# Half 1's bias rows ahead of half 0's network, and half 0's centring behind a memset

### What is the reference?

```python
fmap = lambda t: jax.nn.elu(t) + 1.0
for i in range(NUM_BLOCKS):              # 8
    residual = x
    Q = fmap(x @ Wq[i] + bq[i])
    K = fmap(x @ Wk[i] + bk[i])
    value = x @ Wv[i] + bv[i]
    KV = jnp.einsum('nsh,nsh->nh', K, value)
    Ksum = jnp.sum(K, axis=1)
    Z = 1.0 / (Q * Ksum[:, None, :] + EPS_ATTN)
    V = Q * KV[:, None, :] * Z
    attn_out = gelu(V @ Wo[i] + bo[i])
    x = _ln(attn_out + residual, ln1_s[i], ln1_b[i])
    residual = x
    h = gelu(x @ W1[i] + b1[i])
    ff_out = gelu(h @ W2[i] + b2[i])
    x = _ln(ff_out + residual, ln2_s[i], ln2_b[i])
```

### What does the change do?

Half 1's `biases` move in TensorE's order from behind the second network product of half 0 to right behind half 0's transposes. `biases` waits for two earlier events in place of the denominator: bank 2 for the key maps (`f_ke`), bank 0 for the query map, which has a semaphore of its own now (`f_qd`). This holds for both halves. On VectorE half 0's first centring is issued behind a wait for the variance and a small memset, as half 1's is already, and its product with the root comes ahead of half 1's query maps. `f_qd` takes the place of `p_keyb`, whose event is counted on `p_hot` instead, with the two waits for it raised by one.

```diff
             def queries(h, s, less):
                 own.after(less)
-                return own.mark(V.scalar_tensor_tensor(z(h, 11), ps[h][:, 0, :], col(V_BQ, s), z(h, 4), ALU.add, ALU.max))
-
-            def denominator(h, summed, q_done):
-                own.after(max(summed, q_done))
+                V.scalar_tensor_tensor(z(h, 11), ps[h][:, 0, :], col(V_BQ, s), z(h, 4), ALU.add, ALU.max
+                                       ).then_inc(S_["f_qd"], 1)
+
+            def denominator(l, h, summed):
+                dve.wait_ge(S_["f_qd"], l * 2 + (h + 1))
+                own.after(summed)
...
                 summed = key_sums(0, k_done)
-                denominator(0, summed, queries(0, s, less))
+                queries(0, s, less)
+                denominator(l, 0, summed)
...
                 moments(0, own.n)
-                centred = centred_rows(l, 0, 0)
-                q_done = queries(1, s, queries_less(l, 1))
-                scale(l, 0, 0, centred)
-                denominator(1, key_sums(1, keys(l, 1)), q_done)
+                scale(l, 0, 0, centred_after_root(l, 0, 0))
+                queries(1, s, queries_less(l, 1))
+                denominator(l, 1, key_sums(1, keys(l, 1)))
...
             def biases(l, h, s):
 
-                pe.wait_ge(S_["f_den"], l * 2 + (h + 1))
+                pe.wait_ge(S_["f_ke"], l * 2 + (h + 1))
+                bias_rows(h, 2, 1, s)
+                pe.wait_ge(S_["f_qd"], l * 2 + (h + 1))
                 bias_rows(h, 0, 0, s, range(TILES // 2))
-                bias_rows(h, 2, 1, s)
...
                 turns(l, 0, 0)
+                biases(l, 1, s)
                 scaled(l, 0, 0)
-                for c in range(2):
+                for c in range(3):
                     ffn_in(l, 0, s, c)
-                biases(l, 1, s)
-                ffn_in(l, 0, s, 2)
                 attn_out(l, 1, s)
```

More of the change, by code:

```diff
@@ L302, in network @@
         names = """ld_rb p_rb p_pool p_own ld_const ld_ids ld_x ld_rows0 ld_rows ld_a1 ld_a ld_b ld_cat ld_d ld_gv ld_e ld_f0 ld_f1 ld_g ld_h st_out
-            dve k_mem p_mm p_mmc p_keyb p_hot
+            dve k_mem p_mm p_mmc p_hot
             p_gw
@@ L308, in network @@
             e_xl e_w e_hid e_hi e_lo e_acc e_accc e_accd e_gx e_p1 e_p1c e_p2 e_p2c e_sum e_g1 e_g1c e_g2 e_gw e_gl e_ge e_out
-            f_q f_k f_v f_ke f_qe f_ln f_den f_ratio f_u f_o f_og f_tr f_x f_y f_ft f_w1 f_h f_w2 f_w2g
+            f_q f_k f_v f_ke f_qe f_ln f_qd f_den f_ratio f_u f_o f_og f_tr f_x f_y f_ft f_w1 f_h f_w2 f_w2g
             g_res g_tr g_xf
@@ L663, in _ @@
             copy(batch_cols[:, :, :].rearrange("p a b -> p (a b)"), ps[0][:, 2, 0:3 * B], "p_mmc")
-            act.wait_ge(S_["p_keyb"], 1)
+            act.wait_ge(S_["p_hot"], 5)
             for h in HALVES:
@@ L994, in _ @@
             dve.wait_ge(S_["p_mmc"], PREP["rope"])
-            V.tensor_scalar(key_bias[:, :], vmask[:, 0:QUAD:HD], rope_bias[:, 1:2], None, ALU.mult).then_inc(S_["p_keyb"], 1)
+            V.tensor_scalar(key_bias[:, :], vmask[:, 0:QUAD:HD], rope_bias[:, 1:2], None, ALU.mult).then_inc(S_["p_hot"], 1)
             for h in HALVES:
@@ L1923, in leaf_output @@
                 if n == 0:
-                    pe.wait_ge(S_["p_hot"], 5)
+                    pe.wait_ge(S_["p_hot"], 6)
                 for h in HALVES:
```

### What does the profiler show before the change?

The page is one execution under the profiler, slowest core; times in us unless marked ns, Lnnn a source line. Parts: engine busy times, 40 slices in busy tenths (PEclk is TensorE's granted clock), DMA queues, the critical chain, the costliest instruction groups (busy, mean ns, idle before and its releaser), DMA issues.

```text
span 629.3 us, 9476 instructions
## 1 busy us (share of the span) xinstructions
PE 572.5 (91%) x3262; PEld 409.3 (65%) x3276; DVE 432.4 (69%) x1041; ACT 337.4 (54%) x554; POOL 118.7 (19%) x98
## 2 busy tenths in 40 slices
PE   9677899999978989989897989899899998899997
PEld 4566677888854646555473746565477887477887
DVE  4899536577488677675758586676756577598954
ACT  4074234344435676565766575665744444298742
POOL 0320240232200120113111221111011663100000
PEclk9989999999999999999999999999999999799999
DMA  4123803630005001010101000010000000000001
GB/s 108 53 60 71 251 4 110 140 72 1 1 0 168 0 11 42 1 52 1 50 0 50 0 20 31 0 50 0 2 1 1 1 0 1 0 2 0 2 1 35
DMA packets 43995, 21.90 MB, mean 35 GB/s; under 512 B 14704, under 2 KB 41067, under 8 KB 43958
## 3 DMA queue, kind: packets, MB, share of 16 engines
q1 hardware_dynamic: 43958, 21.42, 12.9%
HBM read 20.82 MB, written 0.52 MB: 34 GB/s over the span
## 4 chain that ended last, share of the span: by engine, by line
PE 72%; DVE 20%; ACT 4%; issue 4%; POOL 0%; DVEq 0%; POOLq 0%
PE ps L1783 10%; PE ps L1703 9%; PE ps L1789 9%; PE ps L1685 9%; PE ps L1914 5%; PE ps L1940 4%; PE ps L1740 3%; PE ps L1761 3%; PE ps L1436 3%; PE ps L1947 2%; PE ps L1769 2%; ACT cf L641 2%; PE ps L1429 2%; DVE zr L1184 2%; PE ps L1599 1%
## 5 line engine op out<-in xcount | busy, mean ns | idle before, releaser
L736 ACT ACTIVATE zr<-ps 128x512 fp32r<-128x512 f32 x96 | 57.4, 598 | 81.3 <-PE ps L1685 77.8
L1184 DVE SCALAR_TENSOR_TENSOR zr<-ps,zr 128x512 fp32r<-128x512 f32 x96 | 64.6, 689 | 49.2 <-ACT zr L736 48.8
L541 POOL TENSOR_TENSOR rstd<-mv,minus_half 128x4 f32<-128x4 f32 x34 | 42.9, 1261 | 267.9 <-DVE mv L937 267.9
L1789 PEld LDWEIGHTS ps<-wl,z 128*128 128x128 f32 x512 | 64.1, 192 | 17.5 <-issue 9.6
L1783 PE MATMUL ps<-cf,wl 128*128 128x512 f32 x128 | 65.3, 612 | 6.9 <-ACT cf L641 6.9
L1789 PE MATMUL ps<-wl,z 128*128 128x128 f32 x512 | 68.4, 276 | 0.0
L808 ACT ACTIVATE z<-ps,vl 128x512 f32<-128x512 f32 x64 | 43.0, 687 | 25.8 <-PE ps L1783 25.7
L1703 PE MATMUL ps<-zr 128*128 128x512 f32 x144 | 47.5, 412 | 8.1 <-DVE zr L1184 7.8
L1436 PE MATMUL ps<-filler 128*128 128x512 bf16 x195 | 50.6, 398 | 1.8 <-POOL filler L530 0.9
L1740 PE MATMUL ps<-cf,wl 128*128 128x512 f32 x96 | 44.6, 600 | 6.1 <-ACT cf L641 6.1
L1685 PE MATMUL ps<-zr 128*128 128x512 f32 x144 | 45.6, 398 | 1.5 <-DVE zr L1112 1.5
(11 more groups left out here) (267 smaller groups left out, 1168.2 us busy)
## 6 DMA issues: line engine op xcount, KB each, us to landing
wl<-in_L_attn_W SPq DMA_DIRECT2D x16, 256.0 KB
big<-in_L_cond_weight SPq DMA_DIRECT2D x32, 64.0 KB, 1.8
arena<-in_L_cond_expert_wi SPq DMA_DIRECT2D x1, 1024.0 KB, 7.1
arena<-in_L_cond_expert_wo SPq DMA_DIRECT2D x4, 256.0 KB, 8.0
big<-in_L_ffn_q_w SPq DMA_DIRECT2D x2, 512.0 KB, 5.3
big<-in_L_ffn_k_w SPq DMA_DIRECT2D x2, 512.0 KB, 7.4
tree_v<-in_L_ffn_v_w SPq DMA_DIRECT2D x2, 512.0 KB, 6.9
arena<-in_L_cond_share_wi SPq DMA_DIRECT2D x1, 768.0 KB, 6.9
```

What stands on the lines that cost most here:

```text
L541: nc.gpsimd.tensor_tensor(rstd[:, half, :], mv[:, half, :, 1], minus_half[:, :], ALU.pow).then_inc(S_["rstd"], 1)
L736: nc.scalar.activation(hidden_part(h, n, 0), ps[h][:, n % 2, :], ACT.Relu).then_inc(S_[k + "_hi"], 1)
L1184: V.scalar_tensor_tensor(hidden_part(h, n, 1), ps[h][:, n % 2, :], 0.0, hidden_part(h, n, 0), ALU.max, ALU.subtract).then_inc(S_[k + "_lo" ...
L1789: ins = T.matmul(ps[h][:, 2, tok(h, i)], z(h, c)[:, tok(h, i)], wl[s][:, 4 * D + FF + c * D:4 * D + FF + (c + 1) * D], start=False, stop=( ...
```

### What were the times without the change?

| | |
|---|---|
| median of 3 runs | 631.35 us (630.35 to 632.39) |
| the profiled execution | 631.18 us, span 629.3 us |
| TensorE, matmuls busy | 572.5 us (91%) |
| VectorE busy | 432.4 us (69%) |
| ScalarE busy | 337.4 us (54%) |
| GpSimd busy | 118.7 us (19%) |
| mean granted TensorE clock | 0.992 of full speed |
| chain that ended last | TensorE 72%, VectorE 20%, ScalarE 4%, issue 4% |

### What did the forecast say?

The prediction took the layers as a single chain changing engines, TensorE products then VectorE and ScalarE per attention. Savings of 0.43 and 0.07 us, partly given back, make about 0.45 us a layer, 3.6 us in eight: 627.7 us, range 625.7 to 629.6.

### Faster or slower?

About level: a run takes 0.42% less time than it did.

The changed kernel took 628.44 us (median, 627.5 to 630.16) against 631.34 us for the kernel before in the same rounds. The ratio is 0.9958, 95% interval 0.9948 to 0.9969: 0.42% faster, near the forecast of 627.7 us and inside its range. The profiled execution took 629.14 us, with a span of 627.4 us. The runs of one kernel spread with their mean granted clock: the changed kernel took 629.99 to 630.16 us at 0.989 of full speed and 627.74 to 628.01 us at 0.995. Against runs of the kernel before at the same clock, taken in the rounds of the experiments, it is 2.1 us faster at 0.992 (four runs against six), 2.3 us at 0.993 (one each) and 2.9 us at 0.994 (two each), so the medians alone do not fix the gain to better than that.

A forecast was written before the change was run, and what follows sets the result against it.

The forecast's parts named there:

- the main term: Half 1's bias rows run in TensorE's 0.79 us hole during ScalarE's scaling, taking 0.43 us off the chain per layer.
- The third product without a break: Third network product directly follows the first two, taking 0.99 instead of 1.06 us, some 0.07 us more gained.
- The next limits: Half 1's weighted values leave up to 0.7 us open; its normalised rows may come late, giving back some of 0.5 us.
- The root: Memset shortens half 0's root from 1.77 to 1.01 us; alone buys little, estimated 0.1 us on half 1's denominator.
- in eight layers: The gain of about 0.45 us a layer holds in all eight layers, 3.6 us together.
- the same work to do, in another order: On VectorE, half 0's earlier centring and root product only reorder its work; no cost was given.
- The way to the other side: Half 0's fillers end about 0.8 us sooner; a halved clock then costs some 2 us a layer, 643 us; slower: 0.04.

### Why was the prediction right, and where its sum missed?

**The cause of the gain.** The bias rows of half 1 left TensorE's chain. They used to run 0.43 us between two network products of half 0; now they run at the start of the 0.79 us in which ScalarE scales half 0's rows and TensorE had been idle. With the bias rows moved and the centring as before, the kernel took 628.96 us against 631.00 us (ratio 0.9967, interval 0.9955 to 0.9980), and the eight layers were 1.74 us shorter, of 2.26 us with both parts. The prediction named this as the main term, and it is.

**The third product without a break.** The prediction expected another 0.07 us from the third network product following the first two directly. In the chain of waits the stretch from the first network product to half 1's attention went from 3.47 to 2.84 us, 0.63 us in all, of which the bias rows are 0.43 us. So the break cost 0.20 us: the third product takes 2.84 - 1.98 = 0.86 us when it follows the others directly, not the 0.99 us that was taken from the mean of the first two.

**The next limits.** The prediction took 0.45 us a layer from 0.43 + 0.07 = 0.50 us, since half 1's weighted values and its normalised rows would come too late for the whole of it. That is the right mechanism, with other sizes. Of 0.63 us, 0.54 us are left where TensorE begins half 0's second network product. The rest goes because half 1's attention takes its weights from VectorE's values: before the change the first of its four weight loads ran at 382.37 us, ahead of the attention's place on the chain at 382.96 us, and now all four run from 382.69 us, 0.05 us behind VectorE, so that the first four products take 0.52 us in place of 0.44 us. The prediction had compared the end of the values with the start of the attention, and counted 0.7 us as open. Another 0.05 us goes at the transposes of half 1's normalised rows, and 0.09 us at an added wait in half 0, told below. That leaves 0.40 us in this layer and 0.42 us in the mean of layers 1 to 7. So the 0.45 us came close in part by luck: the saving was larger than forecast (0.63 against 0.50 us) and so were the losses (0.23 against 0.05 us), of which the added wait was not foreseen.

**The root.** Half 0's inverse root on GpSimd was forecast to fall from 1.77 to 1.01 us by a memset on VectorE ahead of the subtraction, and did. Alone it bought nothing: with only the centring changed, layers 1 to 7 stayed at 35.10 us against 35.09 us. "Alone" is the word that matters. With the bias rows out of the way VectorE's values are the limit, and there the centring takes 0.17 us off their start (0.1 us was estimated for the denominator ahead of them) and 0.18 us off a layer.

**The step that failed: "in eight layers".** The forecast of 0.45 us a layer was multiplied by eight, with VectorE having "the same work to do, in another order". That holds in layers 1 to 7 alone. There VectorE has to wait anyway for ScalarE's exponential of half 1's queries (0.64 us idle in the trace before; 0.30 us idle for the root in its place), so the root costs it nothing. Layer 0 differs in three ways. First, half 1's attention there waits for VectorE as soon as the bias rows are gone: with the bias rows moved and the centring as before VectorE's last product ended at 207.51 us and the attention started at 207.56 us, and the layer gained only 0.06 us. Second, there is no earlier layer's half 1 to finish first, and the exponential is ready: in the trace before it ran from 199.92 us, and VectorE used it at 200.83 us with no idle time. With the new order VectorE waits there for GpSimd's 1.02 us root, and loses 0.40 us. A shorter root gives little for it, as the root took only 1.12 us in layer 0 before. Third, about 0.36 us more is one idle stretch ahead of a VectorE instruction that no other kernel shows; what causes it was not found. In all, layer 0 took 0.70 us longer than before (32.85 against 32.15 us); with the old order put back in layer 0 alone it took 32.09 us. So the eight layers gave 7 x 0.42 - 0.70 = 2.2 us where 3.6 us were forecast. The time fell by 2.9 us and came within 0.8 us of the forecast. That is in part luck, as 0.6 us of the 2.9 us lie outside the layers, in code that the change leaves alone in substance.

**A term left out.** The change gives the query map a semaphore of its own, and VectorE waits twice ahead of the denominator. In half 0 this is on the chain: from the start of the query map to that of the denominator it is 0.86 us, and 0.78 us with the old single wait put back. It costs 0.06 to 0.08 us a layer, and the forecast had put nothing for it.

**The way to the other side** did not happen. The prediction's strongest objection was that the fillers, matmuls whose result nobody reads, would end some 0.8 us sooner ahead of half 0's attention, and that TensorE's clock would fall to half behind that hole. The hole did grow, by 1.03 us: the fillers end 1.22 us before the attention starts (370.49 to 371.71 us), where it was 0.19 us. But the granted clock stays at 1.00, its level of 2.4 GHz, in that stretch and behind it. In the windows of the changed kernel (stretch, its length, busy time of TensorE, weight loads, VectorE, ScalarE, GpSimd, then granted clock, DMA share, GB/s):

```profile
370.00:372.00 2.00, 0.78 (x5) 0.29 (x3) 1.93 (x7) 1.92 (x3) 0.00 (x0) 1.00 0.00 0
372.00:374.00 2.00, 1.71 (x13) 1.24 (x12) 1.35 (x5) 1.02 (x3) 0.00 (x0) 1.00 0.00 0
```

### What carries over to other kernels?

Look for work on the bounding engine that depends on nothing recent, here three-row bias matmuls, and issue it where that engine already waits for another. Then follow the chain to the next engine, since part of the saving stops there: a change worth nothing alone (the earlier root product) was worth 0.18 us a layer once the first limit was gone. Here part of the slack was not there to be used, because TensorE loaded the attention's weights before the attention's own place on the chain. And don't multiply one layer's sum by the number of layers before looking at the first one, which has other waits. Here the earlier root product gave 7 x 0.18 = 1.3 us in the later layers and took back 0.76 us in layer 0, so that the old order in that layer alone is the better kernel by its layers (3.01 against 2.26 us, of which 0.36 us is the idle stretch).

### What did the runs show of the hardware that was not expected?

Which of two engines starts first decides GpSimd's root. When VectorE's subtraction of the mean started 0.03 us ahead of it (374.17 and 374.20 us, in the kernel with the bias rows moved and the centring as before), the root took 1.77 us; when a memset let the root start 0.15 us ahead (375.26 and 375.41 us, the changed kernel), it took 1.01 us, and VectorE's subtraction took 0.69 us in both. The trace of the kernel before has 32 such pairs in its layers, and they divide the same way: in the 12 where the subtraction starts at most 0.03 us ahead of the root or together with it, the root takes 1.64 to 1.77 us; in the 20 where it starts 0.02 us behind or more, 1.01 to 1.12 us. The Trainium skill, page "SBUF — State Buffer", section "Who interferes with whom", says that a VectorE instruction with two inputs in SBUF contends with a GpSimd instruction that reads SBUF, and that whichever issues first makes the other wait. By that rule, the trace agrees for GpSimd: it loses 0.76 us when it comes second. For VectorE the measurement differs: where it came second by 0.15 us its row shows no delay, and where it came second by 0.02 to 0.03 us, as in layer 0 of the kernel before, it took 0.71 to 0.72 us in place of 0.69 us.

A second wait ahead of a VectorE instruction was not free, although its semaphore had been raised by an earlier instruction of VectorE itself. The chain of the changed kernel shows the piece between half 0's query map and its denominator:

```profile
367.87 0.67 DVE z L1244
368.54 0.03 issue
368.56 0.04 DVEq L152
368.61 0.04 issue
368.65 0.14 DVE z L1250
```

The row of VectorE's queue (DVEq) and the second "issue" are 0.08 us. With the old single wait put back, the row of the queue is not there and the denominator starts 0.08 us sooner behind the query map.
